# A fused attention and FP4 feed-forward layer: q's softmax as a tanh, the sums' inverses in PSUM, floors as a maximum over pairs, the last tile in chunks, new orders

**Trace summary.** The page is one execution under the profiler, slowest core; times in us unless marked ns, Lnnn a source line. Parts: engine busy times, 40 slices in busy tenths (PEclk is TensorE's granted clock), DMA queues, the critical chain, the costliest instruction groups (busy, mean ns, idle before and its releaser), DMA issues.

```text
span 129.1 us, 2370 instructions
## 1 busy us (share of the span) xinstructions
PE 120.9 (94%) x783; PEld 100.8 (78%) x783; DVE 120.1 (93%) x281; ACT 103.6 (80%) x267; POOL 114.1 (88%) x123
## 2 busy tenths in 40 slices
PE   3996689999999999999999999999999999999990
PEld 3985576856787776798989778777987889999990
DVE  1898999999999999999999999999999999999850
ACT  0599999999999999999988797885948897485340
POOL 5486789959999999999999999999999999999900
PEclk9999999999999999999999999999999999999999
DMA  4997000000000000000200200020020000000045
GB/s 109 263 272 256 0 8 3 0 3 0 0 0 0 0 5 0 0 0 0 86 3 3 81 0 0 5 81 0 0 77 4 5 0 0 0 0 0 0 161 170
DMA packets 4363, 5.14 MB, mean 40 GB/s; under 512 B 576, under 2 KB 2432, under 8 KB 4352
## 3 DMA queue, kind: packets, MB, share of 16 engines
q1 hardware_dynamic: 3264, 4.44, 10.7%
q10 hardware_dynamic: 1088, 0.56, 1.4%
HBM read 2.90 MB, written 2.10 MB: 39 GB/s over the span
## 4 chain that ended last, share of the span: by engine, by line
PE 88%; ACT 6%; DVE 1%; POOL 1%; issue 1%; POOLq 0%; ACTq 0%
PE ps L587 17%; PE ps L511 15%; PE ps L514 15%; PE ps L569 8%; PE ps L378 7%; PE ps L577 5%; PE ps L631 5%; PE ps L423 3%; PE ps L468 3%; PE ps L469 3%; ACT xn L358 2%; PE ps L504 2%; PE ps L400 2%; PE ps L370 2%; ACT xn_t L374 2%
## 5 line engine op out<-in xcount | busy, mean ns | idle before, releaser
L587 PE MATMUL ps<-wd_t,hq_t 128*128 128x128 f32 x192 | 25.2, 275 | 0.0
L587 PEld LDWEIGHTS ps<-wd_t,hq_t 128*128 128x128 f32 x192 | 23.7, 192 | 1.3 <-ACT hq_t L573 0.2
L514 PE MATMUL ps<-wu_t,xq_t 128*128 128x352 f32 x64 | 23.8, 464 | 0.0
L532 POOL TENSOR_TENSOR yh<-h,h_r 128x704 f32<-128x704 f32 (+1 forms) x20 | 22.8, 1142 | 0.2
L511 PE MATMUL ps<-wg_t,xq_t 128*128 128x352 f32 x64 | 22.8, 466 | 0.1
L565 POOL TENSOR_TENSOR hq<-qh,h_max 128x704 f32<-128x704 bf16 (+1 forms) x19 | 21.9, 1161 | 0.5 <-DVE qh L548 0.4
L573 ACT ACTIVATE hq_t<-ps 128x384 f32<-128x384 f32 x32 | 15.1, 486 | 8.1 <-PE ps L569 8.1
L420 POOL TENSOR_TENSOR kv<-kv 128x288 f32<-128x288 f32 x24 | 19.0, 795 | 0.2
L463 POOL TENSOR_TENSOR o_codes<-kv,q_n 128x1024 f32<-128x1024 f32 x8 | 15.7, 1968 | 0.1
L520 DVE TENSOR_TENSOR h<-silu_sb,ps 128x352 f32<-128x352 f32 x32 | 15.8, 497 | 0.0
L523 DVE TENSOR_REDUCE h_max<-h 128x44 f32<-128x748 f32 (+1 forms) x20 | 15.1, 754 | 0.0
(11 more groups left out here) (121 smaller groups left out, 277.3 us busy)
## 6 DMA issues: line engine op xcount, KB each, us to landing
x_all<-x SPq DMA_DIRECT2D x8, 256.0 KB, 4.6
out<-x_all SPq DMA_DIRECT2D x7, 256.0 KB, 2.5
out<-x_all SPq DMA_DIRECT2D x4, 64.0 KB, 2.0
w_raw<-w_down ACTq DMA_DIRECT2D x1, 176.0 KB, 4.0
w_raw<-w_up ACTq DMA_DIRECT2D x1, 128.0 KB, 3.2
w_raw<-w_gate SPq DMA_DIRECT2D x1, 128.0 KB, 3.0
wqk_raw<-w_qkv ACTq DMA_DIRECT2D x1, 128.0 KB, 4.5
wqkv_t<-w_qkv ACTq DMA_DIRECT2D x1, 64.0 KB, 4.1
```

What stands on the lines that cost most here:

```text
L514: return nc.tensor.matmul(ps[:, k, 0:FF], xq_t[:, b % 2, t * P:(t + 1) * P], wu_t[:, :], start=True, stop=True)
L532: return nc.gpsimd.tensor_tensor(blocks(yh[:, b % 2, ff_span(t, n)], n * HB), h[:, b % 2, h_span(t, n), 0:BLOCK], spread(h_r[:, b % 2, h_s ...
L587: last = nc.tensor.matmul(ps[:, k, t * P:(t + 1) * P], hq_t[:, b % 2, t, c * P:(c + 1) * P], wd_t[:, c * P:(c + 1) * P], start=(first and ...
```

**Starting point.**

| | us |
|---|---|
| median of 3 runs | 130.65 (130.49 to 131.22) |
| the profiled execution's own time | 130.78 |
| its span in the profile | 129.1 |
| VectorE busy | 120.1 (93%), 281 instructions |
| TensorE busy | 120.9 (94%), 783 instructions |
| GpSimd busy | 114.1 (88%), 123 instructions |
| ScalarE busy | 103.6 (80%), 267 instructions |
| TensorE's granted clock | 1.00 of full speed over the span |

**Reference program.**

```python
def attn(x):                                   # x is the layer norm
    q, k, v = split(x @ w_qkv.T)               # 16 heads of 8
    q = einsum('bhtd,hcd->bhtc', q, code) * scale      # two codes c
    k = einsum('bhtd,hcd->bhtc', k, code) * scale
    q = softmax(q, axis=-1) * scale            # over the two codes
    k_exp = exp(k - max(k, axis=2, keepdims=True))     # maximum over time
    k_sum = cumsum(k_exp, axis=2)
    kv = cumsum(einsum('bhtc,bhtd->bhtcd', k_exp, v), axis=2) / (k_sum[..., None] + 1e-9)
    return einsum('bhtc,bhtcd->bhtd', q, kv) @ w_out.T

def fp4(x):                                    # blocks of 16 on the last axis
    s = maximum(max(abs(x), axis=-1) / 6, 1e-12)
    return round_to_grid(x / s) * s

def ffn(x):
    h = silu(fp4(x) @ fp4(w_gate).T) * (fp4(x) @ fp4(w_up).T)   # 352 wide
    return fp4(h) @ fp4(w_down).T

out = x + attn(layernorm(x)) + ffn(layernorm(x))
```

**Patch.** The difference of the logits goes through tanh: softmax over two codes is (1 + tanh(d/2))/2, and the half is folded into a later eviction. The softmax's own sum then no longer enters the denominators, so the inverses are those of k's running sums alone; they are computed in PSUM in place. The block floors are written once beside the maxima, and a maximum over pairs takes the place of a maximum with a constant. Of the last batch, tile 0 is handled on VectorE first and goes through dequantisation, transpose, eviction and the last product in three chunks. The order of all the lists is new: tile 1 is now the last one, the residual of batch 4 stands ahead of the last rounding steps, three groups of TensorE products whose results are not read are gone (14 of 21 products stay), and ScalarE has 15 table loads where it had 13.

```diff
-        def q_relu(b, k):
-            nc.scalar.activation(q_rel[:, b % 2, :, 0:QC], qkv_in(k)[:, :, 0:QC], ACT.Relu)
-            return nc.scalar.activation(q_rel[:, b % 2, :, QC:HC], qkv_in(k)[:, :, 0:QC], ACT.Relu, scale=-1.0)
+        def q_tanh(b, k):
+            nc.scalar.activation(q_t[:, b % 2, :, 0:QC], qkv_in(k)[:, :, 0:QC], ACT.Tanh, scale=-0.5)
+            return nc.scalar.activation(q_t[:, b % 2, :, QC:HC], qkv_in(k)[:, :, 0:QC], ACT.Tanh, scale=0.5)
 
...
-        EQ, SQ = ROW, ROW + TILES * HC
-
-        def q_exp(b, k):
-            return nc.scalar.activation(ps[:, k, EQ:SQ].rearrange("p (j c) -> p j c", j=TILES), q_rel[:, b % 2, :, :], ACT.Exp, scale=-1.0)
-
-        def q_sums(k):
-            return ps[:, k, SQ:SQ + TILES * HEADS].rearrange("p (j h) -> p j h", j=TILES)
-
-        def q_sum(k):
-            return nc.vector.tensor_reduce(q_sums(k), ps[:, k, EQ:SQ].rearrange("p (j c h) -> p j h c", j=TILES, c=CODE), AX.X, ALU.add)
-
         def kv_total(b, k):
             return nc.vector.tensor_tensor(kv[:, b % 2, :, :], kv[:, b % 2, :, :], ps[:, k, 0:ROW].unsqueeze(1).broadcast_to([P, TILES, ROW]), ALU.add)
 
-        def denominators(b, k):
-            for c in range(CODE):
-                last = nc.vector.scalar_tensor_tensor(out=den[:, b % 2, :].rearrange("p (j c h) -> p j c h", j=TILES, c=CODE)[:, :, c, :],
-                                                      in0=kv[:, b % 2, :, KV + c * HEADS:KV + (c + 1) * HEADS], scalar=DEN_EPS, in1=q_sums(k),
-                                                      op0=ALU.add, op1=ALU.mult)
-            return last
-
-        def den_log(b):
-            return nc.scalar.activation(den_ln[:, b % 2, :], den[:, b % 2, :], ACT.Ln)
-
-        def den_guess(b, k):
-            return nc.scalar.activation(ps[:, k, 0:TILES * HC], den_ln[:, b % 2, :], ACT.Exp, scale=-1.0)
-
-        def den_product(b, k):
-            return nc.vector.tensor_tensor(den_p[:, :], ps[:, k, 0:TILES * HC], den[:, b % 2, :], ALU.mult)
-
-        def den_reciprocal(b, k):
-            return nc.vector.scalar_tensor_tensor(out=den_r[:, :], in0=den_p[:, :], scalar=2.0, in1=ps[:, k, 0:TILES * HC], op0=ALU.subtract, op1=ALU.mult)
-
-        def q_scaled(b, k, by=-HEAD_SCALE):
-            return nc.vector.scalar_tensor_tensor(out=q_n[:, b % 2, :, :].rearrange("p j c -> p (j c)"), in0=ps[:, k, EQ:SQ], scalar=by, in1=den_r[:, :],
-                                                  op0=ALU.mult, op1=ALU.mult)
+        def k_sums(b):
+            return kv[:, b % 2, :, KV:ROW]
+
+        def inverses(k):
+            return ps[:, k, ROW:ROW + TILES * HC].rearrange("p (j c) -> p j c", j=TILES)
+
+        def sum_log(b):
+            return nc.scalar.activation(den_ln[:, b % 2, :, :], k_sums(b), ACT.Ln, bias=tiny[:, 0:1])
+
+        def sum_guess(b, k):
+            return nc.scalar.activation(inverses(k), den_ln[:, b % 2, :, :], ACT.Exp, scale=-1.0)
+
+        def sum_ratio(b, k):
+            return nc.vector.scalar_tensor_tensor(out=den_p[:, :, :], in0=k_sums(b), scalar=DEN_EPS, in1=inverses(k), op0=ALU.add, op1=ALU.mult)
+
+        def sum_inverse(b, k):
+            return nc.vector.scalar_tensor_tensor(out=inverses(k), in0=den_p[:, :, :], scalar=2.0, in1=inverses(k), op0=ALU.subtract, op1=ALU.mult)
+
+        def q_scaled(b, k):
+            return nc.vector.scalar_tensor_tensor(out=q_n[:, b % 2, :, :], in0=q_t[:, b % 2, :, :], scalar=1.0, in1=inverses(k), op0=ALU.add, op1=ALU.mult)
 
...
         def o_evict(b, k):
-            return nc.scalar.activation(o_t[:, b % 2, :], ps[:, k, :], ACT.Copy)
+            return nc.scalar.activation(o_t[:, b % 2, :], ps[:, k, :], ACT.Copy, scale=-HEAD_SCALE / 2)
 
         def x_absmax(b):
-            return nc.vector.tensor_reduce(x_abs[:, :], blocks(xn[:, b % 2, :], TILES * XB), AX.X, ALU.max, apply_absolute_value=True)
+            return nc.vector.tensor_reduce(x_abs[:, :, 0], blocks(xn[:, b % 2, :], TILES * XB), AX.X, ALU.max, apply_absolute_value=True)
 
         def x_floor(b):
-            return nc.vector.tensor_scalar(x_max[:, b % 2, :], x_abs[:, :], GRID_MAX * MIN_SCALE, None, op0=ALU.max)
+            return nc.vector.tensor_reduce(x_max[:, b % 2, :], x_abs[:, :, :], AX.X, ALU.max)
 
...
+        def chunk(c):
+            return slice(c * P, min((c + 1) * P, FF))
+
+        def h_dequant_chunk(b, t, c, k):
+            width = (min((c + 1) * P, FF) - c * P) // BLOCK
+            first = t * HB + c * P // BLOCK
+            return nc.vector.tensor_tensor(blocks(hq[:, b % 2, t, chunk(c)], width), blocks(ps[:, k, chunk(c)], width), spread(h_max[:, b % 2, first:first + width], width), ALU.mult)
 
...
+        def hq_transpose_chunk(b, t, c, k):
+            return nc.tensor.transpose(ps[:, k, 0:P], hq[:, b % 2, t, c * P:(c + 1) * P], ident[:, :])
+
+        def hq_evict_chunk(b, t, c, k):
+            return nc.scalar.activation(hq_t[:, b % 2, t, c * P:(c + 1) * P], ps[:, k, 0:P], ACT.Copy)
+
+        def down_chunk(b, t, c, k, first):
+            return nc.tensor.matmul(ps[:, k, t * P:(t + 1) * P], hq_t[:, b % 2, t, c * P:(c + 1) * P], wd_t[:, c * P:(c + 1) * P], start=first, stop=False, skip_group_check=True)
 
...
         def fill_floors():
+            nc.vector.memset(x_abs[:, :, :], GRID_MAX * MIN_SCALE)
+            nc.vector.memset(w_abs[:, :, :], GRID_MAX * MIN_SCALE)
             nc.vector.memset(k_negmax[:, :], 0.0)
+            nc.vector.memset(tiny[:, :], DEN_EPS)
             nc.vector.memset(h[:, :, :, BLOCK:], GRID_MAX * MIN_SCALE)
```

The end of the list of VectorE, its waits left out:

```diff
-            den_reciprocal(7, 5).then_inc(denrec_done, 1)
-            q_scaled(7, 5).then_inc(qn_done, 1)
-            h_shift(7, 1, 1, 6).then_inc(sh_done, 1)
-            h_round(7, 1, 1, 6).then_inc(qh_done, 1)
-            h_shift(7, 0, 1, 4).then_inc(sh_done, 1)
-            h_round(7, 0, 1, 4).then_inc(qh_done, 1)
-            residual(6, 3).then_inc(resid_done, 1)
-            residual(5, 1).then_inc(resid_done, 1)
-            residual(4, 0).then_inc(resid_done, 1)
+            q_scaled(7, 0).then_inc(qn_done, 1)
+            residual(4, 3).then_inc(resid_done, 1)
+            h_shift(7, 1, 1, 0).then_inc(sh_done, 1)
+            h_round(7, 1, 1, 0).then_inc(qh_done, 1)
+            residual(5, 7).then_inc(resid_done, 1)
+            residual(6, 5).then_inc(resid_done, 1)
```

More of the change, by code:

```diff
@@ L360, in x_normalised_act, with x_normalised_pool @@
             return last
+        def x_normalised_pool(b, j0=0, j1=TILES):
+            for j in range(j0, j1):
+                last = nc.gpsimd.tensor_scalar(xn[:, b % 2, j * D:(j + 1) * D], x_all[:, b, j * D:(j + 1) * D], rstd[:, b, j:j + 1], shift[:, b, j:j + 1],
+                                               op0=ALU.mult, op1=ALU.add)
+            return last
         def x_normalised_dve(b, j0=0, j1=TILES):
@@ L364, in x_normalised_dve, with x_normalised_pool @@
                 last = nc.vector.tensor_scalar(xn[:, b % 2, j * D:(j + 1) * D], x_all[:, b, j * D:(j + 1) * D], moments[:, b, j // 2, j % 2, 1:2], rstd[:, b, j:j + 1],
+                                               op0=ALU.subtract, op1=ALU.mult)
+            return last
+        def x_normalised_pool(b):
+            for j in range(TILES):
+                last = nc.gpsimd.tensor_scalar(xn[:, b % 2, j * D:(j + 1) * D], x_all[:, b, j * D:(j + 1) * D], moments[:, b, j // 2, j % 2, 1:2], rstd[:, b, j:j + 1],
                                                op0=ALU.subtract, op1=ALU.mult)
@@ L653, in _ @@
             sp.wait_ge(resid_done, 5)
-            store(6)
+            store(4)
             sp.wait_ge(resid_done, 6)
@@ L657, in _ @@
             sp.wait_ge(resid_done, 7)
-            store(4)
+            store(6)
             sp.wait_ge(resid_done, 8)
@@ new lines, in _ @@
+            sum_log(1).then_inc(denlog_done, 1)
+            h_rscale(0, 0, 1).then_inc(hr_done, 1)
+            act.wait_ge(ot_done, 1)
+            act.wait_ge(yh_done, 1)
+            h_square(0, 1, 1, 7).then_inc(sqh_done, 1)
+            act.wait_ge(denlog_done, 2)
+            sum_guess(1, 2).then_inc(denguess_done, 1)
+            act.wait_ge(up_done, 8)
+            xq_evict(3, 1).then_inc(xqev_done, 1)
+            act.wait_ge(hrec_done, 3)
+            h_rscale(1, 0, 2).then_inc(hr_done, 1)
@@ new lines, in _ @@
+            act.wait_ge(hqT_done, 1)
+            hq_evict(0, 1, 1).then_inc(hqev_done, 1)
+            act.wait_ge(h_done, 12)
+            h_square(0, 3, 1, 0).then_inc(sqh_done, 1)
+            act.wait_ge(hqev_done, 1)
+            act.wait_ge(yh_done, 5)
+            h_square(0, 2, 1, 1).then_inc(sqh_done, 1)
+            act.wait_ge(kvtotal_done, 3)
+            sum_log(2).then_inc(denlog_done, 1)
+            act.wait_ge(oT_done, 2)
+            o_evict(1, 7).then_inc(ot_done, 1)
+            act.wait_ge(up_done, 14)
@@ L1529, in _ @@
-            dve.wait_ge(qsum_done, 3)
-            denominators(2, 2).then_inc(den_done, 1)
+            h_max_of(1, 2, 2).then_inc(hmax_done, 1)
```

(116 more changed lines are left out.)

1981 lines of the change are left out of this document (906 added, 1075 removed).

**Predicted.** VectorE and GpSimd were taken to bound the kernel together from 20 to about 110 us. From 130.65 us, 2.0 us of GpSimd's early idle time and 0.3 us of tail came off: 128.4 us, range 126.2 to 131.0 us.

**Outcome.** Run time went down by 0.64%.

The changed kernel took 129.39 us (median of 13 runs) where the kernel before took 130.49 us beside it. The ratio is 0.9936, 95% interval 0.9916 to 0.9957: 0.64% faster, 0.84 us by the ratio. Some executions of either kernel ran at a granted clock of 0.987 of full speed and took 1.5 to 2 us longer; the ratio is taken over the fast runs and so isn't the quotient of the two medians. Forecast were 128.4 us, about 2.25 us less. The direction held; 0.84 us of the 2.25 us came, and the time lies inside the stated range.

A forecast was written before the change was run, and what follows sets the result against it.

The forecast's parts named there:

- the tail: Last 9.10 us, behind GpSimd's last dequantisation: 0.3 us less, with one residual moved ahead and fewer last products.
- the 2.0 us: From 10 to 30 us: half of GpSimd's 4.0 us of idle time goes as VectorE gets lighter.
- TensorE carried along: TensorE shows full slices, but its matmul ends are modelled, so it was not counted among the engines that bound.
- VectorE's saving: Over the kernel, some 4.5 us less: denominators' multiplications (2.7 us) and the sum of q's exponentials (2.1 us) go.
- The floors: Block floors on VectorE: expected about even, with no gain or loss counted.
- ScalarE was called about even, with slack late: Exponentials of 2.3 us go, two table loads of 1283 ns come; 7.35 us busy of 10 late.
- The rival: q's scaling follows a tanh; GpSimd waits two table loads, 2.6 us, near 133 us; slower by over 0.5%: 0.14.

**Why the prediction was right in direction and wrong in size.**

The forecast was 128.4 us from 130.65: 2.0 us from GpSimd's idle time in 10 to 30 us and 0.3 us from the tail. Measured were 129.39 us beside 130.49, a ratio of 0.9936 (0.9916 to 0.9957), 0.84 us.

**The main cause of the gain is a lighter VectorE, and the part of it that gains even in the old orders is the new form of x's floor.** VectorE's busy time fell from 120.1 to 117.0 us. With only x's floor in its old form, eight instructions of 128x32, the changed kernel took 131.98 us, 2.6 us more: the old form waits until the GpSimd instruction in flight has ended, up to 1646 ns in place of 208 ns at most. In the kernel before, the new floors alone took about 0.5 us off (129.75 beside 130.26 us at the same granted clock; the ratio over all executions that count, 0.9982 with 0.9944 to 1.002, doesn't resolve it). With the load of the removed multiplications and sums put back into the changed kernel as unread instructions of the same shapes, it also took 131.98 us, 1.1% slower than the kernel before. Each of the two put back alone loses more than the whole gain, so the two savings don't add up: without either, VectorE's list is too long for the new orders. But a lighter VectorE isn't worth something wherever it comes: 1.3 us taken off its busy time in the old orders, by narrowing a maximum, gave a ratio of 1.0003. The removed instructions weren't tried alone in the old orders.

**The step that failed is the 2.0 us: that half of GpSimd's 4.0 us of idle time from 10 to 30 us would go once VectorE had less to do.** In the trace after, 3.56 us of the 4.01 us are still there. Over the whole span GpSimd's idle time fell by 1.5 us, 0.65 up to 30 us, 0.67 from 30 to 120 us and 0.16 behind that. Two things were wrong with it. VectorE was no less busy there, 19.72 of these 20 us after 19.57. And a lighter VectorE there doesn't help: with 1.6 us taken off it between 20 and 30 us the changed kernel took 129.67 us, no less. The likely reason is that ScalarE is busy 9.9 us of 10 from 10 to 60 us and TensorE is full from 20 us on. The prediction read ScalarE's slack from 90 to 100 us, 2.65 us of 10, and didn't ask for its load where the gain was to come from.

**The bound was said to be VectorE and GpSimd, with TensorE carried along; no single one of the four engines sets it.** Taking work off one of them in the changed kernel gave 0.4 us at most in the best estimate: an estimated 4.5 us off TensorE a ratio of 0.9905, 3.8 us off GpSimd 0.9914, 2.2 us off VectorE 0.9936, 3.3 us off ScalarE 0.9917, none clear of 0.9936. Taking it off all four gave 0.9819, 1.5 us. Adding work costs on each: 2.2 us more on TensorE cost 1.3 us, 1.75 us on GpSimd 0.9 us, 1.4 us on ScalarE 1.5 us. The chain of waits moves when TensorE has less to do: it is 73% TensorE in the changed kernel, 59% GpSimd when TensorE had less work, 41% ScalarE and 35% VectorE when TensorE and GpSimd both had less. That is the reading of why a saving of 3.1 us on an engine without a gap in its busy time gave 0.84 us: the other three lists are nearly as long.

**VectorE's saving was sized at 4.5 us; 3.1 us is what its busy time shows.** The rows of small instructions overstate what they take. The three removed instructions of each batch sum to 4.8 us by their mean durations; put back, rows of 4.8 us raised the busy time by 3.1 us. The floors' saving, 1.1 us in their rows, is part of the fall of 3.1 us as well. An instruction starts before the one ahead of it has ended: a product that lasts 503 ns in its row takes 0.43 to 0.44 us in the chain.

**The floors were passed over as about even, and they are not.** Eight maxima with a constant took 170 to 774 ns each in the kernel before, mean 332; as maxima over pairs they take 192 to 208 ns, mean 199, though they read twice as much. Put back in the changed kernel they grew to as much as 1646 ns and cost 2.6 us. So the direction was in part luck: about 0.5 us of gain came from a term that the prediction put at nothing. The trace of the kernel before shows the sign, a mean of 332 ns beside 146 ns for a similar floor of the weights.

**ScalarE was called about even, with slack late; it rose by 1.6 us, and its slack wasn't free to use.** The logarithm went from 304 to 398 ns on top of the two table loads, and 1.4 us more on ScalarE in the changed kernel cost 1.5 us.

**What held.** The tail was sized at 0.3 us; GpSimd's idle time at the end fell by 0.16 us, and the chunks undone alone gave 0.9945 (0.9913 to 0.9977), so a gain by them isn't resolved. The fewer unread products on TensorE brought nothing either: the kernel before without its last two groups of them, 0.9 us in the chain of waits, came to a ratio of 1.0022. The rival, waits of GpSimd for the tanh's function table, didn't come: GpSimd is idle only 0.50 us from 30 to 120 us.

**What stays open.** How much of the 0.84 us the new orders would bring with other loads wasn't told apart, since an order fits one set of loads. That the long floors wait for GpSimd is read from their ends, 0.03 to 0.04 us behind those of GpSimd's instructions; no run measured them with GpSimd at rest. Whether the chunks are worth a few tenths isn't settled either. Four residual tiles now stand in the tail, 0.96 us where there was 0.29 us; another order of them wasn't tried.

**What to carry to other kernels.**

Where four engines are all full in the same stretch, no saving on one of them can be read off its rows: here 3.1 us less on one gave 0.84 us, and the new orders, with either part of that load put back, were slower than the old ones. Before a forecast, ask of each engine in the stretch, not over the span, how much time is left. And where one shape of instruction shows a wide spread of durations, see what ends the long ones, and look for a form of it that doesn't vary, even one that does more work.

**What the runs showed of the hardware.**

A VectorE maximum of 128x32 f32 values with a constant, from SBUF to SBUF, took 159 to 1646 ns in one run, and three of the long ones ended 0.03 to 0.04 us after the GpSimd instruction that was in flight beside them. The multiplication of two SBUF operands of 128x352 took 510 to 1812 ns, and each of the five ended 0.37 to 0.39 us after such a GpSimd instruction. A maximum over pairs took 192 to 208 ns, and h's product with one operand in PSUM 449 to 523 ns. This agrees with the Trainium skill, SBUF — State Buffer, section Who interferes with whom, by which VectorE's forms with two SBUF inputs contend with GpSimd, a tensor_scalar can in a mode that uses both ports, and a tensor_reduce never does on trn2; in which mode the floors ran, no trace here shows. GpSimd paid nothing for the short floors: its largest products took 1972 ns on average with the old floors and 1976 ns with the new ones. Behind the long multiplications it did pay, 1.34 us in place of 1.06 us for one instruction and 1.6 us more busy time in all.
